# Two transposes and one normalisation moved to later places in the attention steps of a cross-attention and mixture-of-experts kernel

## The diff under test

The two halves of a row maximum are now taken together in every tile, and `normalize` comes behind both of tile 3 instead of between them. "oT" goes from ahead of the first value products of step g = 1 to behind them. "xT" goes from behind the value products of tile 0 of step g = 2 to tile 1, behind the shift rows' transpose. The ring's banks are dealt out in the new order.

```diff
@@ misc_ops
             if b:
-                ops += {(1, 0, "a"): [("oT", b - 1)], (1, 1, "a"): [("wout", b - 1)], (2, 0, "b"): [("xT", b - 1)],
+                ops += {(1, 0, "b"): [("oT", b - 1)], (1, 1, "a"): [("wout", b - 1)], (2, 1, "b"): [("xT", b - 1)],
                         (2, 3, "a"): [("gate", b - 1)]}.get(at, [])
@@ VectorE's program
                 for u in range(KT):
-                    for c in range(CG):
-                        if KT * n + u + LOOK < TILES:
-                            row_max(*divmod(KT * n + u + LOOK, KT), [c])
-                        if (u, c) == (TURN_AT, 0) and n:
-                            normalize(n - 1)
+                    if KT * n + u + LOOK < TILES:
+                        row_max(*divmod(KT * n + u + LOOK, KT))
+                    if u == TURN_AT and n:
+                        normalize(n - 1)
```

## The program it belongs to

```python
x = x + xattn(ctx, ctx, layernorm(x), mask, W_out, b_out)   # 4 batches, 256 queries, 512 keys, 16 heads of 8
x = x + ffn(layernorm(x), ...)                               # 8 experts, the best 2 of each token, and a shared one

def xattn(values, key, query, mask, W_out, b_out):
    energy = einsum('nqhd,nkhd->nhqk', q, k)
    energy = where(mask == 0, -1e20, energy)
    attn = softmax(energy / sqrt(8), axis=3)
    return einsum('nhqk,nkhd->nqhd', attn, v) @ W_out.T + b_out
def ffn(...):
    # h = silu(x @ w1.T) * (x @ w3.T); h @ w2.T, for each expert, times its gate weight; and once for the shared expert
```

## Baseline

| | us |
|---|---|
| median of 3 runs | 215.56 (215.4 to 215.74) |
| the profiled execution, its own time | 215.52 |
| its span in the profile | 213.7 |
| PE busy | 197.5 (92%) |
| DVE busy | 164.4 (77%) |
| ScalarE busy | 143.7 (67%) |
| GpSimd busy | 131.0 (61%) |

### Its profile

The page is one execution under the profiler, slowest core; times in us unless marked ns, Lnnn a source line. Parts: engine busy times, 40 slices in busy tenths (PEclk is TensorE's granted clock), DMA queues, the critical chain, the costliest instruction groups (busy, mean ns, idle before and its releaser), DMA issues.

```text
span 213.7 us, 5559 instructions
## 1 busy us (share of the span) xinstructions
PE 197.5 (92%) x2142; PEld 125.2 (59%) x2142; DVE 164.4 (77%) x420; ACT 143.7 (67%) x178; POOL 131.0 (61%) x219
## 2 busy tenths in 40 slices
PE   1899899999999999999999999999989999999992
PEld 1564444454545544455454545787778888888871
DVE  5999988989898898987889801589976658767673
ACT  4673778978788777887888868567545544655541
POOL 6067997789897968936416700685705756577640
PEclk9999999999999999999999999999999999999999
DMA  5745999535057320240000005220004511322003
GB/s 173 250 99 96 283 326 214 168 83 175 3 88 235 100 77 3 49 127 6 0 3 3 0 6 148 76 74 25 2 3 149 173 51 54 131 70 67 0 0 98
DMA packets 18122, 19.70 MB, mean 92 GB/s; under 512 B 4720, under 2 KB 12720, under 8 KB 18096
## 3 DMA queue, kind: packets, MB, share of 16 engines
q1 hardware_dynamic: 17488, 18.95, 31.6%
q10 hardware_dynamic: 608, 0.39, 0.7%
HBM read 14.59 MB, written 0.56 MB: 71 GB/s over the span
## 4 chain that ended last, share of the span: by engine, by line
PE 58%; DVE 26%; issue 5%; POOL 4%; ACT 4%; DMA 2%; POOLq 0%; DVEq 0%; ACTq 0%
PE ps L1247 28%; DVE junk L859 15%; PE ps L1232 11%; PE ps L1162 5%; PE ps L1203 3%; PE ps L1217 3%; PE ps L1112 2%; DMA vN<-in_ctx 2%; DVE g_p L1024 1%; DVE o_nat L872 1%; PE ps L1122 1%; DVE prob L1019 1%; DVE k_st L1024 1%; POOL xhat L626 1%; PE ps L1116 1%
## 5 line engine op out<-in xcount | busy, mean ns | idle before, releaser
L859 DVE CUSTOM_DVE_ANT_0 junk<-ps,mask_b 128x512 bf16<-128x512 f32 x128 | 81.7, 686 | 11.1 <-PE ps L1162 10.9
L528 ACT ACTIVATE prob<-ps 128x1024 f32<-128x1024 f32 x64 | 65.4, 1025 | 18.6 <-PE ps L1217 16.5
L791 POOL TENSOR_TENSOR prob<-prob 128x512 f32<-128x512 f32 x32 | 43.6, 1382 | 38.9 <-ACT prob L546 29.5
L1162 PE MATMUL ps<-k_st,q_st 51*64 51x512 bf16 x256 | 41.5, 391 | 4.2 <-DVE rmax L859 3.0
L1247 PE MATMUL ps<-xn_p,w_p 128*128 128x512 f32 x168 | 42.9, 399 | 0.0
L1203 PE MATMUL ps<-q_st,k_st 51*64 51x256 bf16 x512 | 40.9, 277 | 0.0
L1247 PEld LDWEIGHTS ps<-xn_p,w_p 128*128 128x128 f32 x168 | 30.8, 188 | 6.9 <-issue 0.4
L1232 PE MATMUL ps<-prob,v_st 128*32 128x256 f32 x512 | 34.1, 385 | 0.2 <-ACT prob L528 0.2
L546 ACT ACTIVATE prob<-ps 128x1024 f32<-128x1024 f32 x17 | 17.5, 1029 | 17.2 <-PE ps L1247 15.3
L1162 PEld LDWEIGHTS ps<-k_st,q_st 51*64 51x64 bf16 x256 | 13.6, 104 | 22.5 <-issue 10.9
L1217 PE MATMUL ps<-mask_t,identb 64*64 64x512 bf16 x128 | 24.8, 377 | 0.0
(11 more groups left out here) (139 smaller groups left out, 330.6 us busy)
## 6 DMA issues: line engine op xcount, KB each, us to landing
prob<-comb_dram SPq DMA_DIRECT2D x16, 256.0 KB, 3.3
w_raw<-in_ffn SPq DMA_DIRECT2D x9, 384.0 KB, 3.5
k_st<-k_part SPq DMA_DIRECT2D x36, 64.0 KB
mask_i<-in_mask SPq DMA_DIRECT2D x4, 512.0 KB, 5.3
mask_ti<-in_maskT SPq DMA_DIRECT2D x4, 512.0 KB, 6.1
mask_s<-mask_t SPq DMA_DIRECT2D x8, 128.0 KB, 3.1
vN<-in_ctx SPq DMA_DIRECT2D x1, 768.0 KB, 8.4
kT<-in_ctxT SPq DMA_DIRECT2D x1, 512.0 KB, 8.7
```

What stands on the lines that cost most here:

```text
L528: nc.scalar.activation(prob[n % 2][:, u].rearrange("p j q -> p (j q)"), ps[:, bank:bank + 2, :].rearrange("p a q -> p (a q)"), ACT.Exp, sc ...
L791: G.tensor_tensor(own, own, cb[k % 3], ALU.mult).then_inc(scaled_ok, 1)
L859: V.tensor_tensor_reduce(out=junk[:, (CG * tile + c) % 3, :], in0=ps[:, max_bank(n, w, c), :], in1=mask_b[:, QT * b + t, :], scale=1.0, sc ...
L1162: ins = T.matmul(ps[half:half + RG, max_bank(n, w, c), :], rows(q_st, b, c)[:, 2 * g + i, P * t + half:P * t + half + RG], rows(k_st, b, c ...
```

## Expected

PE and DVE were taken to release each other in turn in the attention steps. 1.9 us removed less 1.1 us added, xT zero, made it 0.8 us faster: 214.8 us, range 214.1 to 215.6.

## Timing with the edit

The kernel now needs 0.79% more time.

The changed kernel takes 217.26 us (median of 4 runs, 216.98 to 217.97) against 215.48 us before (4 runs, 215.34 to 215.74): 1.0079 times the time before, with a 95% interval of 1.0059 to 1.0099. By the medians it is slower by 1.8 us, where 0.8 us faster was forecast.

What follows compares the result with a forecast made beforehand.

Steps and rivals of the forecast that it cites:

- keeps its length and only changes its place on the same PE path: zero: The "xT" transpose, moved from tile 0 to tile 1 behind the shift rows' transpose: forecast to cost zero.
- the losses from the late normalisation: Value products waiting for a normalisation that ends 0.61 us later: 0.8 us in steps 4, 8, 12, about 0.3 in 14.
- PE and DVE release each other: Attention steps: PE loses 3.0 us in 7 waits of maxima products and 1.1 us in 3 waits of output transposes.
- Steps 2, 6, 7, 10 and 11 gain 0.38 us each: Tile 3's second maximum no longer has normalisation ahead, so the maxima product's 0.48 us wait shrinks by 0.38; 1.9 us.
- The value products start 0.4 us late in steps 4, 8 and 12: Next value products need the later normalisation; the shift rows' transpose leaves 0.1 us slack, so 0.26 us of each is paid.
- The output transpose behind the value products saves next to nothing: Value products would start at about 81.2, when the late normalisation ends, against 81.26 for the transpose that was there.
- Sum of the normalisation and the output transpose: Attention steps: 1.9 us gained less 1.1 us lost, the output transpose next to nothing; 0.8 us faster, 214.8 us.
- The strongest way to the other side: Full 0.4 us lost in steps 4, 5, 8, 9, 12, 13, 14: 2.8 against 1.9 us, 216.5 us; slower given 0.13.

## Afterwards

### Why the prediction was wrong

The main cause: "xT", a small transpose (128x256, 0.44 us of PE in the traces), had been placed behind the transpose of the shift rows, for which PE has to wait for GpSimd. With xT alone put back at its old place the changed kernel took 215.59 us instead of 217.26, and the kernel before took 215.39 beside it: this move is 1.6 to 1.7 us of a loss of 1.8. The prediction said of it that it "keeps its length and only changes its place on the same PE path: zero". That is the step that failed. The length did stay; the place was not on a path of PE alone. Before, xT ran while GpSimd was finishing the shift rows, so it filled time in which PE would otherwise have had to wait: with xT moved and the normalisation left at its old place, PE waited 0.38 us for GpSimd in step 6. Behind the shift rows xT stands after that wait.

Below, the distance into a step is the time from the output transposes in tile 3 of the step before to those of the step. In steps 6 and 10 PE waits 0.3 us for GpSimd and then does xT, and a maxima product after it waits for the bank that ScalarE empties; the distance into each of these steps is 0.50 us longer than with xT at its old place. How this divides between the two waits no run shows. In step 14 the shift rows and xT share one bank, and xT waits 0.68 us for ScalarE's copy. Two steps of 0.5 and 0.77 in the third (a distance of 7.33 against 6.56 us) less 0.16 given back in steps 7 and 11 make 1.6 us.

With xT in the same later tile but ahead of the shift rows the kernel took 215.74 us beside 215.58 of the kernel before, so it is the order that costs, together with the deal of banks that follows from it. With three banks instead of one in step 14 it took 216.63 beside 215.58: step 14 became 0.91 us shorter, and step 15 0.45 us longer, where the first feed-forward products now met a bank in use.

A second step of the sum failed by less: the losses from the late normalisation were put at 1.1 us and measured 1.85. Together, 1.6 us by xT and 0.8 by these losses lead from the 0.8 us faster that was forecast to 1.6 us slower; the distances of the changed kernel add up to this, and its median is 1.8 above that of before.

Point by point:

- *PE and DVE release each other, and PE loses 3.0 us in its maxima products and 1.1 in the output transposes.* Right. These waits fell to 0.8 and 0.
- *Steps 2, 6, 7, 10 and 11 gain 0.38 us each, 1.9 in all, since the normalisation no longer stands ahead of the last maximum.* Right. With xT at its old place the distances into these steps shrink by 0.37, 0.37, 0.38, 0.37 and 0.37 us, 1.86 in all; with xT moved the gain of steps 6 and 10 is lost again.
- *The value products start 0.4 us late in steps 4, 8 and 12, of which 0.26 is paid, and 0.3 in step 14.* The mechanism is right: the value products now wait 0.45 us for the normalisation. Its size was too small: 0.32, 0.32, 0.41 and 0.35 us, 1.4 instead of 1.1. The sum let them start in the instant in which the normalisation ends; in the changed kernel they start 0.14 us after it, so that in step 12 they are 0.52 us late (2.73 us after the output transposes of the step before, against 2.21), not 0.4.
- *The output transpose behind the value products saves next to nothing in steps 5, 9 and 13.* It saves nothing, and the late normalisation costs there 0.18, 0.17 and 0.10 us, 0.45 in all, that stood at zero in the sum. In step 5, with the output transposes of the step before at 50.45 in both kernels, the value products came at 53.17 where the transpose had stood at 53.00 (below, first the row of the kernel before, then those of the changed one). Of this 0.17 us, 0.14 is again the time from the normalisation's end at 53.03 to PE's start. With the normalisation at its old place the same move of the output transpose does gain, 0.37 us into step 5 (7.08 against 7.45): the two moves spoil each other, since the late normalisation holds the transpose and the value products alike.

```profile
53.00 0.44 PE L1116 MATMUL ps<-cs,o_nat 128*128 128x128 f32 x2 [0.35 <-DVE rmax L859]
```

```profile
52.80 0.23 DVE L872 TENSOR_TENSOR o_nat<-ps,rsum 128x64 f32<-128x64 f32 x1
...
53.17 1.07 PE L1231 MATMUL ps<-prob,v_st 128*32 128x256 f32 x16 [0.45 <-DVE o_nat L872]
```

- *Sum of the normalisation and the output transpose: 0.8 us faster.* With both moved and xT at its old place the kernel was 0.2 us slower (215.59 against 215.39, ratio 1.0001 to 1.0027), and by distances 1.86 was gained and 1.85 lost. With the normalisation alone moved the kernel took 215.34 beside 215.39: nothing. The 3.6 us that the value products wait is thus no measure of what the move costs, for it stands in the place of 3.3 us of older waits for row maxima and of one of 0.47 us for GpSimd.
- *The strongest way to the other side, 216.5 us, by losses of the normalisation in seven steps.* The seven steps do lose, but by 1.85 us together and not 2.8, and this is no more than the gain. The slower time came from the term that had been set to zero, the place of xT.

One thing that would separate the normalisation's cost further was not tried: value products that don't wait for it. They write the same PSUM bank that DVE reads, in other columns. The Trainium skill says in "PSUM — Partial Sum Buffer", section "PSUM bank collisions raise a hardware error", that two engines may not be in one bank and quarter of the partitions at once even in different columns. No run here shows it; in all traces read the value products start after the normalisation's end.

### What to carry to other kernels

Moving a piece of work past a point of synchronisation is not neutral, even on a saturated engine and at the same length: ahead of the point it can fill the wait, behind it it is added to it (here 1.6 us by a transpose of 0.44 us in three steps). Before a piece is moved, read when the other engine's release comes (here, in step 6 of the kernel before, GpSimd's end at 63.80 us against PE's start at 64.24), since a gain made elsewhere brings the engine there earlier and turns small slack into a wait: with 0.37 us gained in step 6 and xT still at its old place, PE started at 64.01 against GpSimd's end at 63.82, with next to nothing to spare. And where buffers are dealt out in order of issue, work out the new deal too, above all at the end of the loop, where it can fall to a single buffer, and where another deal can meet what comes after the loop.

A wait that a trace lists is not its cost. With the normalisation alone moved, eight waits for it, 3.7 us, replaced eight for the row maxima, 3.3 us, and the time stayed. With the output transpose moved too and xT at its old place, the value products wait eight times, 0.45 us each time, and the distances into these steps grow by 0 to 0.41 us. The wait in step 3 costs nothing (6.61 us before and after), for there PE had waited 0.47 us for GpSimd later in the step, and no longer does. It is the distances from step to step that told gain from loss here.

### What was not expected of the hardware

The order in which both maxima of tile 3 are read before the normalisation, and the one in which it comes between them, took the same time within the interval (0.9998, 0.9982 to 1.0013), although five steps change by 0.37 us or so one way and seven by 0.08 to 0.40 the other. From the end of the normalisation on DVE to the first value product on PE the trace of the changed kernel has 0.14 us (53.03 to 53.17 in step 5).
